# A graph layer with gathered neighbours: a bias addition changes engines, and the folds, self terms and additions change places

**Trace summary.** One profiled execution on the slowest core, in us unless ns is written; L12 is line 12 of the kernel. 1 busy time (PEld: TensorE's weight loads), 2 busy tenths in 40 slices (PEclk: granted clock), 3 DMA queues, 4 the chain that ended last, 5 costly groups with the idle time before them and its releaser, 6 DMA issues.

```text
span 153.4 us, 1786 instructions
## 1 busy us (share of the span) xinstructions
PE 94.3 (61%) x451; PEld 75.5 (49%) x451; DVE 105.9 (69%) x307; ACT 75.6 (49%) x176; POOL 87.9 (57%) x113
## 2 busy tenths in 40 slices
PE   0799907999920944169138777499898621009930
PEld 0686407994610933158137377585463621009910
DVE  6829999969999999998882803403710499997033
ACT  0454867309505899034009995807051639165050
POOL 8999047777777777777772477777877400000000
PEclk9999995555555598555555557789996975555555
DMA  4889999833335332112220194122121100005000
GB/s 103 199 346 343 425 398 220 196 98 104 81 103 105 83 67 56 51 51 51 53 56 21 18 261 167 42 57 59 35 51 51 53 2 0 0 0 149 9 0 27
DMA packets 11182, 16.08 MB, mean 105 GB/s; under 512 B 3252, under 2 KB 8538, under 8 KB 11172
## 3 DMA queue, kind: packets, MB, share of 16 engines
q1 hardware_dynamic: 7892, 9.41, 19.8%
q0 software_dynamic: 2624, 6.13, 15.2%
q10 hardware_dynamic: 656, 0.43, 1.2%
HBM read 14.55 MB, written 1.41 MB: 104 GB/s over the span
## 4 chain that ended last, share of the span: by engine, by line
DVE 29%; PE 19%; issue 14%; DMA 12%; ACT 12%; POOL 11%; ACTq 1%; SPq 1%; DVEq 0%; POOLq 0%
POOL g L451 11%; PE aggp L1243 10%; DVE top_j L735 7%; DMA g<-d_table,top_j 6%; DVE adj_sb L727 4%; ACT adj_sb L535 3%; DVE stats L912 3%; DMA xt<-in_x_dram 3%; DMA adj_sb<-in_adj_dram 3%; PE aggp L1259 3%; DVE pay L729 3%; DVE y L940 2%; PE work_ps L1159 2%; ACT diag_w L551 2%; DVE g L841 2%
## 5 line engine op out<-in xcount | busy, mean ns | idle before, releaser
L451 POOL DMA_INDIRECT g<-d_table,top_j x62 | 61.3, 989 | 24.5 <-issue 16.8
L542 ACT ACTIVATE g<-g 128x512 f32<-128x512 f32 (+1 forms) x20 | 11.2, 581 | 22.5 <-DVE g L841 22.4
L1243 PE MATMUL aggp<-adj_sb,g 128*128 128x128 f32 (+2 forms) x84 | 18.6, 387 | 2.6 <-ACT g L542 2.6
L1243 PE MATMUL aggp<-w_split,g 128*128 128x64 f32 (+4 forms) x52 | 10.1, 349 | 14.7 <-ACT g L542 14.7
L1243 PEld LDWEIGHTS aggp<-w_split,g 128*128 128x128 f32 x52 | 9.9, 287 | 15.2 <-ACT g L542 14.9
L1243 PEld LDWEIGHTS aggp<-adj_sb,g 128*128 128x128 f32 x84 | 14.8, 255 | 5.0 <-ACT g L542 3.0
L729 DVE MAX8 pay<-adj_sb 128x8 f32<-128x1356 f32 x9 | 14.2, 1574 | 0.3
L498 ACT ACTIVATE scratch<-adj_sb 128x1356 bf16<-128x1356 f32 x9 | 11.9, 1327 | 4.8 <-DVE adj_sb L727 4.8
L735 DVE FIND_INDEX8 top_j<-pay,adj_sb 128x8 uint32<-128x1356 f32 x9 | 14.1, 1565 | 0.0
L535 ACT ACTIVATE adj_sb<-ident,pay 128x128 f32<-128x128 f32 x36 | 10.9, 387 | 5.9 <-DVE pay L783 5.9
L1159 PE MATMUL work_ps<-pay,pick 128*128 128x145 f32 x34 | 9.0, 450 | 7.3 <-DVE pick L796 7.3
(11 more groups left out here) (183 smaller groups left out, 217.6 us busy)
## 6 DMA issues: line engine op xcount, KB each, us to landing
adj_sb<-in_adj_dram SPq DMA_DIRECT2D x8, 677.0 KB, 6.8
g<-d_table,top_j POOLq DMA_INDIRECT x62, 2.7
out_dram<-y SPq DMA_DIRECT2D x1, 576.0 KB
xt<-in_x_dram SPq DMA_DIRECT2D x2, 256.0 KB, 4.0
d_table<-d_rows SPq DMA_DIRECT2D x2, 256.0 KB, 5.0
adj_sb<-in_adj_dram SPq DMA_DIRECT2D x1, 391.4 KB
adj<-in_adj_dram SPq DMA_DIRECT2D x1, 253.5 KB, 23.6
adj<-in_adj_dram SPq DMA_DIRECT2D x1, 246.5 KB
```

The costliest lines, as they stand in the source:

```text
L451: pool.indirect_dma_start(g[:, FIRST_SLOT[p] + k, :], None, table, bass.IndirectOffsetOnAxis(ix[:, lo + k:lo + k + 1], 0)).then_inc(g_in[u ...
L542: nc.scalar.activation(gs, gs, ACT.Gelu).then_inc(gelu_done, 1)
L1243: ins = pe.matmul(aggp[:, a:b], g[:, FIRST_SLOT[p] + k, :], w_of(p, k)[:, a - lo:b - lo], start=False, stop=(k == COUNT[p] - 1), skip_grou ...
```

**Starting point.**

| | before |
|---|---|
| time, median of 3 (lowest to highest) | 156.73 us (155.51 to 157.6) |
| the profiled execution: its time, its span | 155.34 us, 153.4 us |
| VectorE (DVE) busy | 105.9 us, 69% |
| TensorE (PE) busy, mean granted clock | 94.3 us, 61%; 0.674 |
| GpSimd (POOL) busy | 87.9 us, 57% |
| ScalarE (ACT) busy | 75.6 us, 49% |
| L727 on wide lists, 9 together | 6.8 us |
| L451 gathers of `top_j`, 62 | 61.3 us |

**Task.**

```python
# x (1354, 128), adj (1354, 1354): sparse, degrees fall with the row number, diagonal never zero
s = x @ msg_w[:, :D].T
d = x @ msg_w[:, D:].T
messages = gelu(s[:, None, :] + d[None, :, :] + msg_b)
aggregated = einsum('ijd,ij->id', messages, adj)
new = concatenate([x, aggregated]) @ upd_w.T + upd_b
h = gelu(new) + x
y = x + layernorm(h) * ln_w + ln_b
out = layernorm(y)
```

**Modification.** Five things. The addition `xb = x + ln_b`, three instructions, goes from GpSimd (before its first gather) to VectorE (after the additions of piece 12). The folds (small matrices for the split lists) go from the middle of the scans to ahead of the first one, and GpSimd clears `fold_pad` earlier for it; the first list's index is found before the second list's scan. The self sums go behind `picks(2)`, the self weights are made in two parts, for tiles 4 to 10 early and for tiles 0 to 3 later. Additions, signs, weights and slots are put in other places on VectorE, ScalarE and TensorE. Tile 0's pack goes ahead of its last list in `PIECES`.

```diff
-              + [("pack", 1)] + [("list", v) for v in range(HALF, V)] + [("pack", 2)])
+              + [("pack", 1)] + [("list", v) for v in range(HALF, V - 1)] + [("pack", 2), ("list", V - 1)])
# GpSimd
+            pool.memset(fold_pad[:, :, :], 0.0).then_inc(fold_padded, 1)
             pool.memset(base_row[:, :, :], 0.0).then_inc(base_cleared, 1)
...
-            pool.memset(fold_pad[:, :, :], 0.0).then_inc(fold_padded, 1)
...
-            pool.wait_ge(lnb_in, 16)
-            for k in range(BANKS):
...
-                pool.tensor_tensor(xb[:, a:b, :], xt[:, a:b, :], lnb_bc[:, :].unsqueeze(1).broadcast_to([P, b - a, D]),
-                                   ALU.add).then_inc(xb_done, 1)
# ScalarE
-            def self_weights():
-                act.wait_ge(self_lit, 1)
-                for t in range(TILES):
+            def self_weights(n, a, b):
+                act.wait_ge(self_lit, n)
+                for t in range(a, b):
...
-            weights(5, REST)
+            slots(3, 4)
+            weights(6, REST)
+            act.wait_ge(diag_in, 32)
+            self_weights(1, 4, TILES)
+            signs(HALF, HALF + 1)
+            weights(WIDE, WIDE + 1)
+            signs(HALF + 1, HALF + 3)
+            pack_rows(1)
             slots(4, 5)
...
             slots(5, 6)
-            weights(REST, WIDE)
-            act.wait_ge(fold_ready, len(SIZES))
-            weights(WIDE, WIDE + 3)
+            weights(WIDE + 3, WIDE + 4)
+            self_weights(2, 0, 4)
             slots(6, 7)
+            pack_rows(2)
             self_rows()
-            weights(WIDE + 3, WIDE + 4)
-            slots(7, 8)
-            pack_rows(2)
-            act.wait_ge(diag_in, 32)
-            self_weights()
-            slots(8, 11)
+            slots(7, 10)
             heavy_rows()
...
             update(2)
-            slots(13, 14)
...
-            slots(14, len(PIECES))
+            slots(13, len(PIECES))
# VectorE
+            def input_bias():
+                v.wait_ge(lnb_in, 16)
+                for k in range(BANKS):
...
+                    v.tensor_tensor(xb[:, a:b, :], xt[:, a:b, :], lnb_bc[:, :].unsqueeze(1).broadcast_to([P, b - a, D]),
+                                    ALU.add).then_inc(xb_done, 1)
...
             v.wait_ge(masks, 3)
+            folds()
             largest(0)
-            scan(0)
+            columns(0)
+            largest(1)
             scan(1)
...
             adds(3, 4)
+            v.wait_ge(heavy_ready, 1)
+            self_lights(1, 4, TILES)
+            pack_columns(0)
+            pack_nodes(0)
             scan(10)
             flag_mids(1)
-            folds()
...
             flag_mids(2)
-            pack_nodes(0)
+            adds(5, 6)
             flag_ranks(2)
             pack_columns(1)
-            self_sums()
+            pack_nodes(1)
             flag_rows(2)
-            pack_nodes(1)
+            adds(6, 7)
...
             prepare_rows(0)
-            adds(5, 6)
+            self_lights(2, 0, 4)
             prepare_ids(0)
...
+            adds(7, 8)
             prepare_pairs(0)
             picks(2)
-            adds(6, 8)
+            self_sums()
+            adds(8, 9)
             pack_columns(2)
             pack_nodes(2)
-            adds(8, 11)
+            adds(9, 12)
             heavy_rows()
-            adds(11, 13)
+            adds(12, 13)
+            input_bias()
...
             centre(1)
-            adds(13, 14)
             centre(2)
             scaled(0)
-            adds(14, 15)
+            adds(13, 14)
             norms(0)
-            adds(15, 16)
+            adds(14, 17)
             normed(0)
-            adds(16, len(PIECES))
+            adds(17, len(PIECES))
# TensorE
             slots(4, 5)
-            ranks(2)
             rows(2)
             places()
             back(2)
+            slots(5, 6)
             prepare(0)
-            slots(5, 6)
             spread_ids(0)
             new_start(2)
+            pack_rows(2)
             slots(6, 7)
-            pack_rows(2)
+            row_terms(0)
             slots(7, 8)
             self_slots()
-            row_terms(0)
-            slots(8, 11)
+            slots(8, 10)
             heavy_rows()
             new_start(3)
-            slots(11, 13)
+            slots(10, 13)
```

More of the change, by code:

```diff
@@ L592, in _ @@
             s_copy(0)
-            signs(0, 2)
+            signs(0, 1)
             s_copy(1)
-            signs(2, 3)
+            signs(1, 2)
             dT_copy()
             s_copy(2)
+            signs(2, 3)
+            s_copy(3)
             signs(3, 4)
-            s_copy(3)
-            signs(4, 5)
             s_copy(4)
             slots(0, 1)
-            signs(5, REST)
+            signs(4, REST)
             slots(1, 2)
@@ L606, in _ @@
             weights(0, 2)
+            signs(REST + 1, WIDE)
             slots(2, 3)
-            signs(REST + 1, WIDE)
-            weights(2, 5)
+            weights(2, 4)
             pack_rows(0)
             signs(WIDE, WIDE + 1)
+            weights(4, 6)
+            signs(WIDE + 1, HALF)
             slots(3, 4)
-            signs(WIDE + 1, HALF)
-            weights(5, REST)
+            weights(6, REST)
[5 more added lines that the diff above has]
+            pack_rows(1)
             slots(4, 5)
[L616 to L619, removed]
+            signs(HALF + 3, V)
+            weights(REST, WIDE)
+            weights(WIDE + 1, WIDE + 3)
             slots(5, 6)
-            weights(REST, WIDE)
-            act.wait_ge(fold_ready, len(SIZES))
-            weights(WIDE, WIDE + 3)
+            weights(WIDE + 3, WIDE + 4)
+            self_weights(2, 0, 4)
             slots(6, 7)
+            pack_rows(2)
             self_rows()
-            weights(WIDE + 3, WIDE + 4)
-            slots(7, 8)
-            pack_rows(2)
-            act.wait_ge(diag_in, 32)
-            self_weights()
-            slots(8, 11)
+            slots(7, 10)
             heavy_rows()
-            slots(11, 12)
-            weights(WIDE + 4, WIDE + 6)
+            slots(10, 12)
+            weights(WIDE + 4, WIDE + 5)
             slots(12, 13)
@@ L642, in _ @@
             update(2)
-            slots(13, 14)
             act.preload_act_table(ACT.Sqrt)
             root(0, 0)
-            weights(WIDE + 6, len(PIECES))
+            weights(WIDE + 5, len(PIECES))
             root(0, 1)
             act.preload_act_table(ACT.Gelu)
-            slots(14, len(PIECES))
+            slots(13, len(PIECES))
             sums(3)
@@ L797, in picks, with self_lights @@
                                     ALU.is_equal, ALU.mult).then_inc(pick_ready, 1)
+            def input_bias():
+                v.wait_ge(lnb_in, 16)
+                for k in range(BANKS):
+                    a, b = k * TPB, min((k + 1) * TPB, TILES)
+                    v.wait_ge(x_in[k], 16)
+                    if b > FULL:
+                        v.wait_ge(xtail_in, 16)
+                    v.tensor_tensor(xb[:, a:b, :], xt[:, a:b, :], lnb_bc[:, :].unsqueeze(1).broadcast_to([P, b - a, D]),
+                                    ALU.add).then_inc(xb_done, 1)
+            def self_lights(n, a, b):
+                v.wait_ge(diag_in, 32)
+                link(v.tensor_scalar(light_row[:, a:b], heavy[:, a:b], 0.5, None, ALU.is_le))
+                v.tensor_tensor(self_v[:, a:b], diag_v[:, a:b], light_row[:, a:b], ALU.mult).then_inc(self_lit, 1)
             def self_sums():
@@ L977, in _ @@
             v.wait_ge(adj1_pad, 2)
+            scan(8)
             adds(2, 3)
-            scan(8)
             scan(9)
             adds(3, 4)
+            v.wait_ge(heavy_ready, 1)
+            self_lights(1, 4, TILES)
+            pack_columns(0)
+            pack_nodes(0)
             scan(10)
             flag_mids(1)
-            folds()
             scan(11)
             flag_ranks(1)
-            pack_columns(0)
             scan(12)
             flag_rows(1)
-            adds(4, 5)
             scan(13)
@@ L995, in _ @@
             v.tensor_scalar(heavy[:, 2:4], light[:, REST:WIDE], 0.5, None, ALU.is_le).then_inc(heavy_ready, 1)
+            adds(4, 5)
             scan(14)
@@ L1256, in self_slots @@
                 pe.wait_ge(self_gelu, 1)
-                pe.wait_ge(diag_w_ready, 1)
+                pe.wait_ge(diag_w_ready, 2)
                 for t in range(TILES):
@@ L1268, in _ @@
             s_features(3)
+            s_features(4)
             node_ids()
-            s_features(4)
             for k in range(BANKS):
@@ L1276, in _ @@
             new_start(0)
+            ranks(0)
             new_start(1)
-            ranks(0)
             pack_rows(0)
@@ L1286, in _ @@
             pack_rows(1)
+            ranks(2)
             slots(4, 5)
-            ranks(2)
             rows(2)
```

**Outcome.** Faster: a run takes 3.6% less time than it did.

The kernel became faster: 151.02 us median (150.49 to 151.07, 4 runs) against 157.16 us (155.51 to 158.11, 4 runs). The ratio is 0.9635, 95% interval 0.955 to 0.972, so about 5.7 us. The profiled executions took 151.07 and 155.34 us, with spans of 149.2 and 153.4 us, so the two traces show 4.2 to 4.3 us of it.

The account below looks back on a forecast made before the run. VectorE was taken to bound the kernel until about 80 us, TensorE nearly full from 88 to 118. Middle 3 + 2.4 + 1.9 - 1 = 6.3, plus about 1.5, against 1.45: net 6.4, 156.7 to 150.3; predicted 150.0 us (146.0 to 153.8).

Parts of the forecast that it names:

- about 1.5 us: Middle of the kernel: gain expected on TensorE, out of its 2.7 us wait for the self weights.
- nearly full from 88 to 118 us: TensorE was taken as nearly full in this stretch, with the norms and tile 0's sums behind it.
- The 4.4 us of VectorE's stall: First diagonal multiply, 4.65 us, read as held by GpSimd's three bias additions; without them the scans start 4.4 us sooner.
- I let VectorE keep only 3 of the 4.4 us: Front: 3 us counted, since the first addition already waited 1.34 us for its gather while the adjacency loads.
- The folds (2.4 us) and self sums (1.9 us): VectorE: folds move from the scans to a 2.87 us gap before the first; self sums go behind the flags, into a wait.
- I had charged 1 us for this: VectorE's middle: about 1 us taken off for additions moved forward, which let ScalarE and TensorE begin their slots sooner.
- The tail: End of the kernel: piece 13's six products leave a wait and join the path, costing 1.45 us.
- The bias additions on VectorE: Moved from GpSimd, they were to fall into a 9 us wait of VectorE.
- The rival I gave: Gathers' data land only with the adjacency, near 31.9 us; half-clock TensorE sets the middle; about 2 us left, 155 us.

**Why the prediction was right, and where its sum was wrong.**

I predicted 150.0 us (146.0 to 153.8) and faster; 151.02 us was measured, ratio 0.9635 (0.955 to 0.972), about 5.7 us. The direction and the size were right. The sum behind them was not: it put nearly all of the gain on VectorE, and most of it came from the order of work on TensorE and ScalarE.

**The main cause** is the new order of work between 60 and 95 us. I call "the front" what the change does before that: the bias additions off GpSimd, the folds ahead of the first scan, the first list's index before the second scan. With the front undone and all other moves kept, the kernel was 3.6 us (2.1 to 5.1) faster than the kernel before, ratio 0.977 (0.968 to 0.987); with the front alone it took 153.0 us against 155.0 by the means, about 2 us. The stretch that became shorter runs from VectorE's index of the heavy row to ScalarE's copy of tile 0's pack: 13.1 us before, 6.6 us after, and 6.8 us with the front undone, though VectorE came 3.1 us later there than in the kernel before. Two things did it. ScalarE makes seven of the eleven self weights and a pack's weights from 62 to 67 us, while VectorE still scans, and the other weights that stood ahead of piece 6's gelu (some 7 us of them, from 81.5 to 88.5 us) by 76 us. So TensorE no longer waits 1.90 us for piece 6 (one of the twenty groups of gathered rows), nor 2.70 us for the self weights. And TensorE sums tile 0's pack before piece 6 and not behind it, and does piece 5 earlier. The copy of that pack came 7.2 us earlier (94.19 to 87.00). With the self weights alone put back late, the changed kernel lost 3.3 us by the means and 4.9 by the ratios (0.995, 0.989 to 1.001); 3.2 us of it is seen as TensorE's longer wait for the heavy row's terms. In the new order those weights stand in front of these terms, so this is their price there, and it can't be added to that of another move. I had given all this "about 1.5 us", for the self weights alone, and had read TensorE as nearly full from 88 to 118 us; it was busy for only 3.30 of the 6 us from 94 us on, and there was room to gain.

**The 4.4 us of VectorE's stall**: I read VectorE's first multiply, 4.65 us for 0.28 us of work, as held up by GpSimd's three bias additions, and that is what the runs show in the main. It ended 0.16 us after them. With the additions put back in the changed kernel, another multiply took 2.08 us and ended 0.15 us after them; with the front undone, the second one took 2.94 us and ended 0.15 us after them. The Trainium skill, "SBUF — State Buffer", section "SBUF: two separate sides", says that the two engines share one port pair as an exclusive lock, and that a VectorE instruction with two inputs in SBUF, the memory on the chip, is shut out only by a GpSimd instruction that reads SBUF. The traces agree in this: multiplies were held, while FIND_INDEX8 beside the same additions took its usual 1.56 us and MAX8 its usual 1.57. One thing stays open. In the kernel before, the held multiply is recorded as begun at 10.65 us, and the first addition at 11.71; in the 1.06 us between them GpSimd cleared a tile and made two small copies, and beside that same clearing a multiply at 10.55 us took 0.29 us. What held it until 11.71 us is not shown.

**"I let VectorE keep only 3 of the 4.4 us"** is the step that failed. At tile 10's multiply 0.75 us were left. I had seen the wait for the first gather (1.34 us, now 3.09), and not that tile 10's adjacency came only at about 35 us, hidden before because VectorE was as late. Its load of 391 KB was issued at about 13.6 us (an estimate: the fourth of six that are issued from 11.85 us on in 3.51 us), so it took some 21 us, where the loads of 128 rows and 677 KB landed 7.2 us after their issue (median). It is not the DMA engines' total: with that load of 74 rows split into 64 and 10, the wait was gone and the kernel took 147.6 us, ratio 0.944 (0.938 to 0.949). The Trainium skill, "DMA: Bandwidth & Descriptors", section "Why a DMA increments its semaphore by 16 and not by 1", says that a load runs on the largest number of engines up to 16 that divides its rows. By that rule it would be 2 for 74 rows, 16 for 64 and 10 for 10 (an estimate from that section). The faster run agrees with it; the number of engines itself was not seen.

**The folds (2.4 us) and self sums (1.9 us)** did leave the scans, but VectorE was only 0.74 us ahead when it had the heavy row's index (81.10 to 80.36). The places were filled by pack columns and nodes, additions moved forward and waits for the diagonal and for TensorE. I had charged 1 us for this. With the front alone, without those fillings, it was 1.8 us ahead at that index.

**The tail** was right: six more products made it 9.61 and not 8.49 us, 1.1 us, where I had put 1.45. The bias additions on VectorE (1.79 us) fell into its wait of 10 us, as said.

**Not foreseen: 2.3 us given back** between the heavy rows' sum and the copy of the sums (a lead of 7.2, then 4.9 us). Sixteen 64-wide products now stand there and not eight (1.0 us), and TensorE's granted clock fell to half at 107 us, where before it was full until 114 (about 1.3 us, an estimate from the products' durations at either level). What the order gave beyond my 1.5 us made up for this and for the lost part of the front; that the net came out near my figure was chance. The rival I gave, that data still land only with the adjacency, was half true: it took most of the front. Its other half, that TensorE sets the middle at half clock so that only 2 us are left, did not come: most of the gain was won on TensorE.

**Open**: the front's own share (about 2 us) has no interval. What TensorE's order is worth by itself is not shown: with tile 0's pack back behind piece 6 and the heavy rows' terms behind the self products, the ratio was 0.978 (0.966 to 0.991), the same as with the bias additions back on GpSimd, and only the trace shows the pack 1.7 us later and a new wait of 2.17 us. ScalarE's weights other than the self weights, and piece 5's earlier place, were not tried apart.

**What to carry to other kernels.**

Before adding up what an engine saves, look for transfers that land just behind its present pace: a wait that is zero now may be one load away from being the limit, and its shape may be the cause, not its bytes. In a stage where engines feed each other by turns, what one engine makes for a later step belongs in its idle time, however far ahead; by the times measured, that was worth more here (3.6 us) than what was taken off the busiest engine (about 2 us). And a forecast that comes true says nothing yet about its terms: check each at its own place in the trace.

**What the runs showed of the hardware.**

A load of 391 KB and 74 rows let VectorE start only at 34.86 to 38.65 us in the five traces where it was waited for, some 21 to 24 us after its issue (an estimate, from the issue times of its group); split into 64 and 10 rows it was in before 33.1 us, and the 19 loads behind it in SyncE's queue were issued in 22.2 us and not in 31.0. In three traces a VectorE multiply got through only 0.15 to 0.16 us after the last of three GpSimd additions in a row, and took 4.65, 2.94 and 2.08 us for 0.28 us of work; a multiply that began at 10.55 us was through in 0.29 us, and one that began at 10.65 was held. TensorE's granted clock fell to half at 107 us in the changed kernel. In the windows from 94, 100 and 104 us it had been busy for 6.00 of 6, 3.54 of 4 and 3.00 of 3 us, with the clock at 0.76, 1.00 and 1.00. In the kernel before it was busy for 3.30, 3.63 and 3.00 us in the same windows, at 0.78, 0.87 and 1.00, and the clock stayed at the upper level until 114 us. The engine was the busier one where the clock fell sooner; why is not settled by these runs.
